# Adjacency values of the edges by an indirect gather, and the edges sorted in the first stage's last slots

**Profiler page.** How to read it: one execution, slowest core, us unless ns; L and a number is a source line. 1 busy time by engine, 2 the same in 40 slices (tenths; PEclk the granted TensorE clock), 3 DMA queues, 4 the chain that set the end, 5 groups by cost and what they waited for, 6 DMA issues and landing times. The chain is left out here.

```text
span 500.8 us, 7465 instructions
## 1 busy us (share of the span) xinstructions
PE 457.8 (91%) x2418; PEld 387.5 (77%) x2418; DVE 375.7 (75%) x767; ACT 311.3 (62%) x446; POOL 99.5 (20%) x105
## 2 busy tenths in 40 slices
PE   5999997889969999999999999997489999988992
PEld 5898986767857787878899878875268898977991
DVE  2777777389684679778576867646799999678886
ACT  4676665578643675564656455544778876724897
POOL 3445457000000000000001033101133223124320
PEclk9999999999988999999999999999589999989997
DMA  5621220000000000000000000000222110000223
GB/s 192 209 64 49 56 59 5 1 0 0 1 0 0 1 1 1 0 2 0 0 1 1 1 1 1 0 1 1 63 63 64 50 56 0 2 2 0 105 97 134
DMA packets 8522, 16.09 MB, mean 32 GB/s; under 512 B 1456, under 2 KB 1840, under 8 KB 8240
## 3 DMA queue, kind: packets, MB, share of 16 engines
q1 hardware_dynamic: 8496, 15.75, 9.7%
HBM read 11.56 MB, written 4.19 MB: 31 GB/s over the span
## 5 line engine op out<-in xcount | busy, mean ns | idle before, releaser
L565 ACT ACTIVATE gate<-ps,bias_gate 128x1024 f32<-128x1024 f32 (+1 forms) x115 | 119.3, 1087 | 61.9 <-PE ps L1005 60.5
L1005 PE MATMUL ps<-hT_hi,wl_hi 128*128 128x512 f32 (+1 forms) x230 | 73.7, 403 | 6.8 <-DVE adj_edge L740 4.2
L1005 PE MATMUL ps<-hT_hi,wl_lo 128*128 128x512 f32 (+1 forms) x230 | 73.0, 400 | 0.0
L1005 PE MATMUL ps<-hT_lo,wl_hi 128*128 128x512 f32 (+1 forms) x230 | 69.3, 401 | 0.1
L810 DVE TENSOR_TENSOR gate<-gate,tanh_c 128x1024 f32<-128x1024 f32 (+1 forms) x31 | 36.9, 1190 | 38.7 <-ACT tanh_c L542 38.6
L452 POOL TENSOR_TENSOR h_whole<-hT_hi,hT_lo 128x1024 f32<-128x1024 f32 x6 | 16.0, 2658 | 245.9 <-PE ps L1005 245.9
L1005 PEld LDWEIGHTS ps<-hT_hi,wl_hi 128*128 128x128 f32 x230 | 43.1, 191 | 18.2 <-issue 6.1
L1005 PEld LDWEIGHTS ps<-hT_lo,wl_hi 128*128 128x128 f32 x230 | 43.4, 191 | 11.5 <-DVE hT_lo L828 0.6
L1005 PEld LDWEIGHTS ps<-hT_hi,wl_lo 128*128 128x128 f32 x230 | 43.7, 192 | 10.8
L542 ACT ACTIVATE tanh_c<-cell 128x1024 f32<-128x1024 f32 (+1 forms) x24 | 24.5, 1022 | 35.9 <-DVE cell L775 19.3
L777 DVE TENSOR_TENSOR gate<-gate 128x1024 f32<-128x1024 f32 (+1 forms) x16 | 19.3, 1208 | 28.5 <-ACT gate L565 28.5
(11 more groups left out here) (161 smaller groups left out, 971.3 us busy)
## 6 DMA issues: line engine op xcount, KB each, us to landing
xs<-in_x SPq DMA_DIRECT2D x32, 256.0 KB, 2.6
out<-res SPq DMA_DIRECT2D x14, 256.0 KB, 2.0
wl_raw<-in_WihT SPq DMA_DIRECT2D x1, 1024.0 KB, 5.0
wl_raw<-in_WhhT SPq DMA_DIRECT2D x1, 1024.0 KB, 5.5
out<-res_last SPq DMA_DIRECT2D x2, 256.0 KB, 2.0
adjT_raw<-in_adjT SPq DMA_DIRECT2D x1, 256.0 KB, 2.6
adj_raw<-in_adj SPq DMA_DIRECT2D x1, 256.0 KB, 2.9
layers_raw<-in_layers SPq DMA_DIRECT2D x1, 192.5 KB, 4.0
```

Of the source, the lines that this page charges most:

```text
L565: nc.scalar.activation(flat(gate[g][par], nw), ps[:, 2 * g:2 * g + 2, 0:nw * HB], GATE_FUNC[g], bias=bias_gate[:, p - 1, r:r + 1]).then_in ...
L1005: return nc.tensor.matmul(out_, lhsT, rhs, start=start, stop=stop, skip_group_check=True)
```

**Starting point.**

- time, median of 3 runs: 502.3 us (502.25 to 504.05)
- the profiled execution's own time, its span: 502.62 us, 500.8 us
- busy in the span: TensorE (PE), its weight load (PEld): 457.8 us (91%), 387.5 us (77%)
- VectorE (DVE), ScalarE (ACT), GpSimd (POOL): 375.7 (75%), 311.3 (62%), 99.5 us (20%)
- first matmul of the recurrence: at 90.17 us
- last F, I, G and O gates on ScalarE: from 344.58 us
- DMA: 16.09 MB, a mean of 32 GB/s

**Computes.**

```python
h = relu(einsum('ts,bsh->bth', adj, x @ Wg0 + bg0))
h = relu(einsum('ts,bsh->bth', adj, h @ Wg1 + bg1))
for p in range(1, 5):                          # windows of p nodes, an LSTM over each
    last = lstm_last(Wih[p-1], Whh[p-1], bih[p-1], bhh[p-1], windows(h, p))
    h[:, arange(nw) * p + (p - 1), :] = last
x = layernorm(x + h)
...
e = einsum('behd,hd->beh', leaky_relu(Xq[:, src] + Xq[:, dst], 0.2), a)
e = e + log(adj[src, dst] + 1e-8)[None, :, None]
attn = softmax of e over the edges that have the same src
Y = segment_sum(attn[..., None] * Xv[:, dst], src)
x = layernorm(x + Y @ W_out.T)
```

**Change tried.** The ends are still sorted by the same permutation, but VectorE now makes the comparisons (GpSimd did), and does them, the ranks and `order` in slot NK + 1 of the first stage; TensorE's products follow at the end of its slot NK + 1, into the banks of the first stage's z, and VectorE copies them and forms the index src * 256 + dst in slot NK + 2. GpSimd then gathers adj[src, dst] from memory with two indirect DMAs of 128 elements each. The load of adj as rows, the one-hot products, the picking and the F gate's waits for it are gone. GpSimd makes its conversions of the iotas at the start, and the keys ahead of its last four slots. `gather`, `scatter` and the flags are made at steps 19, 22, 25, 28 and 29. The load of adj_raw, its tile and those of the one-hot products are dropped; their lines and the constants are left out below.

```diff
-    ENDS_STEP, ROWS_STEP = 1, 8
-    assert all(STEPS[n]["s"] == 0 for n in range(ENDS_STEP + 3)) and all(STEPS[n]["s"] == 0 for n in (ROWS_STEP - 1, ROWS_STEP))
-    ENDS_FULL = next(n for n in range(NS) if STEPS[n]["s"] > 0)
-    assert ENDS_FULL > ENDS_STEP + 2 and ROWS_STEP > ENDS_FULL and STEPS[ROWS_STEP + 1]["s"] > 0
-    GATHER_STEP, SCATTER_STEP, LIN_STEP = 13, 16, 18
+    GATHER_STEPS, SCATTER_STEP, PEN_STEP, LIN_STEP = (19, 22), 25, 28, 29
+    assert all(STEPS[n]["s"] > 0 and STEPS[n + 1]["s"] > 0 for n in (*GATHER_STEPS, SCATTER_STEP, PEN_STEP, LIN_STEP))
...
         sp.dma_start(ends_ci[:, :, :], ends).then_inc(ends_in, 16)
-        for t, d in ((bias_ih, bih), (bias_hh, bhh), (lin_raw, linear), (adj_raw, adj)):
+        for t, d in ((bias_ih, bih), (bias_hh, bhh), (lin_raw, linear)):
...
                                 base=0, pattern=[[-1, P]], channel_multiplier=1).then_inc(consts, 1)
+        nc.gpsimd.tensor_copy(iota_row[:, :], iota_i[:, :]).then_inc(consts, 1)
+        nc.gpsimd.tensor_copy(iota_col[:, :], iota_ci[:, :]).then_inc(consts, 1)
...
-        stages(pool, NK, 4, 6, first)
+        stages(pool, NK, 0, 6, first)
...
         pool.wait_ge(ends_in, 32)
-        nc.gpsimd.tensor_copy(iota_row[:, :], iota_i[:, :])
-        nc.gpsimd.tensor_copy(iota_col[:, :], iota_ci[:, :])
-        nc.gpsimd.tensor_copy(ends_c[:, :, :], ends_ci[:, :, :])
+        pool.wait_ge(consts, 3)
+        link(nc.gpsimd.tensor_copy(ends_c[:, :, :], ends_ci[:, :, :]))
...
         link(nc.gpsimd.tensor_tensor(key_row[:, :], key_row[:, :], iota_row[:, :], ALU.add))
-        link(nc.gpsimd.tensor_scalar(key_col[:, :], ends_c[:, :, 0], float(E), None, ALU.mult))
+        link(nc.gpsimd.tensor_scalar(key_col[:, :], ends_c[:, :, 0].bitcast(F32), float(E), None, ALU.mult))
         link(nc.gpsimd.tensor_tensor(key_col[:, :], key_col[:, :], iota_col[:, :], ALU.add))
+        assert keys[0] == KEYS
+        for i in range(NK, NK + 4):
+            first(i, i % 2)
+        pool.wait_ge(graph_dve, ENDS_AT)
         for j in range(ET):
-            nc.gpsimd.tensor_scalar(less[:, j, :], key_row[:, :], key_col[:, j:j + 1], None, ALU.is_lt)
-            last = nc.gpsimd.tensor_copy(ends_b[:, j, :, :], ends_c[:, j, :].unsqueeze(2).to_broadcast([P, 2, P]))
-        link(last)
-        assert keys[0] == KEYS
+            nc.gpsimd.indirect_dma_start(adj_edge[:, j:j + 1], None, adj, bass.IndirectOffsetOnAxis(ap=adj_at[:, j:j + 1], axis=0)
+                                         ).then_inc(edge_in, 16)
...
+        count = [0]
+        def link(ins):
+            count[0] += 1
+            ins.then_inc(graph_dve, 1)
+            dve.wait_ge(graph_dve, count[0])
+        link(nc.vector.memset(same[:, :], 0.0))
+        def edge_order():
+            dve.wait_ge(pool_prep, KEYS)
+            for j in range(ET):
+                last = nc.vector.tensor_scalar(less[:, j, :], key_row[:, :], key_col[:, j:j + 1], None, ALU.is_lt)
+            link(last)
+            for j in range(ET):
+                last = nc.vector.reduce_sum(rank[:, j:j + 1], less[:, j, :], AX_X)
+            link(last)
+            for j in range(ET):
+                last = nc.vector.tensor_scalar(order[:, j, :], iota_row[:, :], rank[:, j:j + 1], None, ALU.is_equal)
+            link(last)
+        def sorted_ends():
+            dve.wait_ge(graph_pe, 1)
+            nc.vector.tensor_copy(ends_row[:, :, :].rearrange("p c e -> p (c e)"), ps_z[0])
+            link(nc.vector.tensor_copy(ends_sc[:, :, :].rearrange("p j c -> p (j c)"), ps_z[1][:, 0:2 * ET]))
+            link(nc.vector.scalar_tensor_tensor(out=adj_at[:, :], in0=ends_sc[:, :, 0], scalar=float(T), in1=ends_sc[:, :, 1],
+                                                op0=ALU.mult, op1=ALU.add))
+            assert count[0] == ENDS_AT
...
                                         bias0_deg[:, :].unsqueeze(1).to_broadcast([P, 2, T]), ALU.add).then_inc(h1_sum, 1)
+            if isinstance(i, int) and i == NK + 1:
+                edge_order()
...
                                         ALU.subtract).then_inc(u_split, 1)
+            if isinstance(i, int) and i == NK + 2:
+                sorted_ends()
...
-        count = [0]
-        def link(ins):
-            count[0] += 1
-            ins.then_inc(graph_dve, 1)
-            dve.wait_ge(graph_dve, count[0])
-        dve.wait_ge(small_in, 16 * 5)
+        dve.wait_ge(small_in, 16 * 4)
...
-        dve.wait_ge(pool_prep, KEYS)
-        for j in range(ET):
-            link(nc.vector.reduce_sum(rank[:, j:j + 1], less[:, j, :], AX_X))
-            link(nc.vector.tensor_scalar(order[:, j, :], iota_row[:, :], rank[:, j:j + 1], None, ALU.is_equal))
-        assert count[0] == GRAPH_ORDER
-        def set_up_ends():
-            dve.wait_ge(graph_pe, 1)
-            link(nc.vector.tensor_copy(ends_row[:, :, :].rearrange("p c e -> p (c e)"), ps[:, 4, :]))
-            link(nc.vector.tensor_copy(ends_sc[:, :, :].rearrange("p j c -> p (j c)"), ps[:, 5, 0:2 * ET]))
+        def set_up(n):
             for j in range(JT):
-                link(nc.vector.tensor_scalar(src_node[:, j, :], ends_row[:, 0, :], iota_col[:, j:j + 1], None, ALU.is_equal))
-            link(nc.vector.memset(same[:, :], 0.0))
-            assert count[0] == GRAPH_NODES
-            for j in range(ET):
-                last = nc.vector.tensor_scalar(dst_edge[:, j, :], iota_row[:, :], ends_sc[:, j, 1:2], None, ALU.is_equal)
-            link(last)
-            assert count[0] == GRAPH_EDGES
-        def set_up_rows():
-            dve.wait_ge(graph_pe, 2)
-            for j in range(ET):
-                link(nc.vector.tensor_tensor(picked[:, :], ps[:, 4, j * T:(j + 1) * T], dst_edge[:, j, :], ALU.mult))
-                link(nc.vector.reduce_sum(adj_edge[:, j:j + 1], picked[:, :], AX_X))
-            link(nc.vector.tensor_scalar(adj_edge[:, :], adj_edge[:, :], EPS_LOG, None, ALU.add))
-            assert count[0] == GRAPH_DVE
-        def set_up(n):
-            if n == ENDS_STEP:
-                set_up_ends()
-            if n == ROWS_STEP:
-                set_up_rows()
-            if n == GATHER_STEP:
-                for j in range(JT):
+                if n == GATHER_STEPS[j]:
                     link(nc.vector.tensor_scalar(gather[:, j, 1, :], ends_row[:, 1, :], iota_col[:, j:j + 1], None, ALU.is_equal))
-                    link(nc.vector.tensor_tensor(gather[:, j, 0, :], src_node[:, j, :], gather[:, j, 1, :].bitcast(F32), ALU.add))
+                    link(nc.vector.scalar_tensor_tensor(out=gather[:, j, 0, :], in0=ends_row[:, 0, :], scalar=iota_col[:, j:j + 1],
+                                                        in1=gather[:, j, 1, :].bitcast(F32), op0=ALU.is_equal, op1=ALU.add))
+                    assert count[0] == GATHER_AT[j]
...
                 for j in range(ET):
-                    link(nc.vector.tensor_scalar(scatter[:, j, :], iota_row[:, :], ends_sc[:, j, 0:1], None, ALU.is_equal))
+                    last = nc.vector.tensor_scalar(scatter[:, j, :], iota_row[:, :], ends_sc[:, j, 0:1], None, ALU.is_equal)
+                link(last)
+                assert count[0] == SCATTER_AT
+            if n == PEN_STEP:
...
                 link(nc.vector.tensor_scalar(pen[:, :], same[:, :], BIG, -BIG, ALU.mult, ALU.add))
+                assert count[0] == PEN_AT
...
                 link(nc.vector.tensor_tensor(lin_lo[:, :], lin_raw[:, 0, :], lin_hi[:, :].bitcast(F32), ALU.subtract))
+                dve.wait_ge(edge_in, 16 * ET)
+                link(nc.vector.tensor_scalar(adj_edge[:, :], adj_edge[:, :], EPS_LOG, None, ALU.add))
+                assert count[0] == LOG_AT
...
                 adj_product(ps_h2[1 - par], u_hi[1 - par], u_lo[1 - par]).then_inc(h2_ps, 1)
+            if isinstance(i, int) and i == NK + 1:
+                sorted_ends()
+        def sorted_ends():
+            pe.wait_ge(graph_dve, ORDER_AT)
+            pe.wait_ge(z_split, NK)
+            for c in range(2):
+                for j in range(ET):
+                    mm(ps_z[0][:, c * E:(c + 1) * E], ends_c[:, j, c:c + 1].to_broadcast([P, P]), order[:, j, :], j == 0, j == ET - 1)
+            for r in range(ET):
+                for j in range(ET):
+                    last = mm(ps_z[1][:, 2 * r:2 * r + 2], order[:, j, r * P:(r + 1) * P].bitcast(F32), ends_c[:, j, :].bitcast(F32),
+                              j == 0, j == ET - 1)
+            last.then_inc(graph_pe, 1)
...
-        def set_up(n):
-            if n == ENDS_STEP:
-                pe.wait_ge(graph_dve, GRAPH_ORDER)
-                for c in range(2):
-                    for j in range(ET):
-                        mm(ps[:, 4, c * E:(c + 1) * E], ends_b[:, j, c, :], order[:, j, :], j == 0, j == ET - 1)
-                for r in range(ET):
-                    for j in range(ET):
-                        last = mm(ps[:, 5, 2 * r:2 * r + 2], order[:, j, r * P:(r + 1) * P].bitcast(F32), ends_c[:, j, :], j == 0, j == ET - 1)
```

(36 more changed lines are left out.)

**Predicted.** TensorE was taken to bound the recurrence's start, VectorE to pace the first stage's last slots. Sum: 502.3 - 11.0 (wait, slow clock, products, VectorE work) + 2.4 (longer drain) = 493.7 us, between 490.8 and 497.5.

**Outcome.** The kernel now needs 1.7% less time.

The changed kernel takes 494.4 us (median of 4 runs, 493.6 to 495.5) against 503.2 us for the kernel before beside it (502.25 to 504.69): a ratio of 0.9833, 95% interval 0.9813 to 0.9853. The profiled execution of it is the longest of its four, 495.5 us, with a span of 493.5 us against 500.8 us before.

The account below looks back on a forecast made before the run.

Parts of the forecast that it names:

- TensorE's wait for VectorE to pick the adjacency values, and the low clock behind it, go with the gather: At one recurrence step: the 4.18 us wait and the slow clock behind it both go, some 6.7 us.
- the forecast's three terms: In the recurrence: 4.18 us wait, slow clock losing 1.75 plus about 0.8 us, and adjacency-row product of about 1.5 us go.
- The drain of the first stage grows by 2.4 us: Last first-stage slots: six VectorE operations, about 2.3 us, ahead of the u addition shift the drain by about 2.4 us.
- its rival case: Wait and slow clock return elsewhere, clock falls as recurrence starts: 4.3 us gain against 2.4 and 2.6, ending at 503.0 us.
- The sort's products and copies leave the first steps, worth 2.8 us: Recurrence: ends' products (about 1.5 us together) leave, as does the VectorE work in front of the 1.29 us wait.
- What is gained at step 9 stays gained: Behind the 11.0 us gained on the path, TensorE is busy nearly throughout, so the gain was expected to stay.

**Why the prediction was right, and which steps were off.**

The forecast was 493.7 us, and 494.4 us was measured; the gain was put at 8.6 us (from 502.3) and was 8.7 (from 503.2). It rested on four claims.

TensorE's wait for VectorE to pick the adjacency values, and the low clock behind it, go with the gather. This held, and it is the main cause of the outcome: with the gather alone, and the sort left where it was, the kernel took 495.1 us against 502.8, while with the sort's place alone, and the one-hot product kept, it took 502.8, no change, and showed the same wait of 4.18 us at step 9. Between the states of steps 7 and 9 (the products by which VectorE makes the new state of a step) the gather is worth 8.7 us in all three traces that have it, against 8.2 us that the forecast's three terms (4.18 of waiting, 2.55 of low clock, 1.5 of product) add up to. The price of the clock was tested by itself: with products that nobody reads put into the wait of the kernel before, the wait stayed, the clock did not fall (it was 0.50 behind the wait without them), and 2.69 us were gained there. The Trainium skill says the same of a loop that waits for DMAs, on the page "TensorE: Matmul & The Clock Gate", in the section "HAM oscillation — how this bites in real kernels": a wait that lets the clock fall makes the products behind it start slow, so that it costs more than its own length. The trace agrees, here with a wait for VectorE: 4.18 us of wait and another 2.7 behind it.

The drain of the first stage grows by 2.4 us: this step failed. It took the sort's six VectorE operations (put at 2.3 us from 0.39 us as the most that one takes, though one in the trace before took 0.42; 2.08 us measured) as the whole cost, and the products that apply the sort as free, since they fall into waits. But in the profiled execution TensorE waits 1.07 and 2.23 us in those slots, the clock falls to 0.50 behind that, and the drain grew by 5.07 us. Counted from the last h addition, VectorE's u_lo, on which the drain's last products wait, was ready 1.96 us later than before (8.11 us against 6.15), which is about the sort's work. At the low clock the sort's products then held up these last products by 1.83 us (0.05 before), and from there to the recurrence it took 4.33 us in place of 3.00. With ten products put into the second wait the clock stayed at 1.00, the drain grew by 2.26 us, and the kernel took 492.5 us: the VectorE term was right, the sort's products were free at the upper clock, and the clock was missing from the sum. The forecast had a fall of the clock behind the longer drain in its rival case only, at 2.6 us; it cost 2.81.

The sort's products and copies leave the first steps, worth 2.8 us. For the sort's move by itself this was near: with the one-hot product kept, the time from the recurrence's first product to the state of step 7 was 2.93 us shorter. For the whole change it was too small, as the gather also takes away work of VectorE at step 1 (the one-hot matrices that the product and the picking read). The forecast priced what VectorE does there by the one TensorE wait that it caused (1.29 us), but VectorE was the slower engine in these steps: its set-up work stood in front of the state of step 1 for 2.7 us (105.53 to 108.27 in the trace before), and without it that state follows its predecessor 4.28 us later in place of 7.01. With the ten products in the drain the changed kernel gained 3.9 us up to the state of step 7. Without them 2.4 us are seen, since its first passes ran at the low clock.

What is gained at step 9 stays gained: this held for the change, which is 7.23 us ahead at step 9, 7.25 at the first addition of the graph stage (y), and 7.3 at the end of its trace. Three of the four other kernels that were traced gave 1.4 to 1.8 us back in the graph stage, where the clock fell a second time (below).

So the total is better than its parts, and that is luck in part. In the profiled execution the steps add up to 8.7 - 5.07 + 2.4 = 6.0 us, where 8.6 were forecast, and another 1.15 us came from an earlier start that no step of the forecast has. That execution is the slowest of the four; the three others were 0.65 to 1.9 us faster and have no trace, so how the 8.7 us of the median split up is not shown. The sort's move is worth nothing that can be measured by itself (ratio 1.0003, interval 0.9987 to 1.0019): its 3.07 us in the drain and the 2.93 us in the steps cancel.

**What to carry to other kernels.**

An idle TensorE is priced by its wait plus what its clock does behind it (here 4.18 and 2.69 us): look at the granted clock in the stretch behind every long wait, and also where several short waits follow each other. Work on a side path that has to pass through the main path's memory (here the F gate's banks) binds the main path to the slowest engine's order; a gather that goes around it, issued over 200 us ahead of its reader, cost nothing on the path here. Before work is moved into "idle" slots, ask which engine sets their pace: in this drain TensorE was idle because it waited for ScalarE and VectorE, VectorE had no idle time in front of the u addition, and 2.08 us of work put there made the drain 2.26 us longer even with the clock held up.

**What the runs showed of the hardware.**

The clock fell without one long wait. In the drain of the change it fell behind waits of 1.07 and 2.23 us, with little work between them; in the kernel before, it stayed up behind waits of 1.81 and 1.32 us in the same drain. How long the clock then stays low differs between traces of nearly the same code: from about 84 to 97 us in the change, from about 85.5 to 89 us with the sort moved and the one-hot product kept. The profiled execution of the change had a mean clock of 0.958, its other three runs had 0.968 and took 493.6 to 494.85 us, so they may have had the shorter fall; no trace of them shows it.

The start varies likewise. The first h addition came at 11.67 to 12.92 us in the six traces: at 11.67, 11.88 and 12.38 us in the three kernels with the sort in the drain, which also have the conversions of the iotas at GpSimd's start, and at 12.56 to 12.92 us in the three without. So the change may have a part in it; that was not tested. In the two that were read there, TensorE's pairs of 256-column products go from 0.63 to 0.40 us at about 10.7 us (before) and 8.6 us (after): the clock's first rise came at another product. The Trainium skill's page "TensorE: Matmul & The Clock Gate", section "What's actually happening", says that the count of slow products at a kernel's start varies from run to run. The count differs between these two traces as well, but they are of two kernels, so no run here shows it for one kernel.

A gain can be given back by the clock in a later stage. The kernel with the gather alone (the sort left where it was) is 9.12 us ahead at the first y and 7.3 us at the end. Windows of TensorE in its graph stage:

```profile
356.00:358.00 2.00, 2.00 (x12) 0.96 0.46 126
...
360.00:362.00 2.00, 0.23 (x1) 1.00 0.14 54
362.00:364.00 2.00, 2.00 (x8) 0.75 0.04 17
364.00:366.00 2.00, 2.00 (x9) 0.50 0.31 118
366.00:368.00 2.00, 2.00 (x13) 0.90 0.36 105
```

The clock had risen at 356 us, TensorE then waited 2.39 us for VectorE, and it fell once more for about 3.5 us. In the change it rose only at about 360 us, stood through the wait that followed (1.41 us) and was 1.00 from there to 384 us. From the sixth to the eighth y the one takes 9.96 us (361.54 to 371.50), the other 8.38 (363.43 to 371.81). That a second fall costs 1.6 us here is read from these traces. It comes in the three that give 1.4 to 1.8 us back (the gather alone, and both kernels with products put into a wait) and in none of the other three; why it comes in some and not in others was not tested.
